# Moving mask arithmetic, transposes and row operations within the order of work of a four-layer attention kernel

## The edit

On TensorE, in each step of layers 0 and 1, the transposes of bank 0 come before the subtractions of banks 2 and 3, those of bank 1 before the input transposes, those of bank 2 before the output projection; ScalarE moves bank 0 out before its third exponential. VectorE makes the self mask one step earlier (`w` 4), the sums of the context one step earlier (5 and 6), and the cross mask at `w` 11, all ahead of the residual.

In the rounds, the transposes of the normalised input (`in`) come before the gate matmuls. In round 1, the transposes of group 2's fused rows (`l_back`) come after round 1's first scores, k's transposes (`kt`, `ks`) after the values, and the normalisation, scale and shift of these rows are on VectorE (`l2_rows`, two fused operations for each of two tiles) where VectorE and GpSimd shared them.

```diff
@@ HALVES[0] @@
-             ("l_gate", 2), ("t0", 0), ("in", 1), ("t1", 0), ("q0", 1), ("q1", 1)),
+             ("in", 1), ("l_gate", 2), ("t0", 0), ("t1", 0), ("q0", 1), ("q1", 1)),
@@ OPENING[1] and SECOND @@
-            (("q2", 1), ("q3", 1), ("kt", 1), ("ks", 1), ("pv0", -1), ("pv1", -1), ("t0", 0), ("out", -1), ("t1", 0),
-             ("l_back", 2)),
+            (("q2", 1), ("q3", 1), ("pv0", -1), ("pv1", -1), ("kt", 1), ("ks", 1), ("t0", 0), ("out", -1), ("t1", 0)),
-        SECOND = (HALVES[0][:5] + (("kt", 1), ("ks", 1)) + HALVES[0][5:], HALVES[1])
+        SECOND = (
+            (("s0", 0), ("s1", 0), ("l_back", 1), ("pv0", -1), ("pv1", -1), ("l_in", 2), ("kt", 1), ("ks", 1), ("k", 2),
+             ("l_text", 2), ("out", -1), ("l_gate", 2), ("t0", 0), ("in", 1), ("t1", 0), ("q0", 1), ("q1", 1)),
+            HALVES[1],
+        )
@@ TensorE, each step w @@
                 subtract_max(w, 1)
+                transpose_probs(w, 0)
                 subtract_max(w, 2)
                 subtract_max(w, 3)
-                transpose_probs(w, 0)
+                transpose_probs(w, 1)
                 if w + 2 < NW:
                     transposes_in(w + 2)
-                transpose_probs(w, 1)
                 if w in (VIS, VIS + 1):
                     pooled_visual(w - VIS)
+                transpose_probs(w, 2)
                 if older:
                     project_out(w - 2)
-                transpose_probs(w, 2)
@@ ScalarE, each step w @@
                 exps(w, 1)
+                evac_pt(w, 0)
                 exps(w, 2)
-                evac_pt(w, 0)
@@ VectorE, each step w @@
+                if w == 4:
+                    self_mask()
+                if w in (5, 6):
+                    visual_sums(w - 5)
+                if w == VIS + 3:
+                    cross_mask()
                 if older:
                     residual(w - 2)
-                if w == 5:
-                    masks()
-                if w in (6, 7):
-                    visual_sums(w - 6)
@@ ScalarE, round 1, first half @@
+            def joining():
+                evac_t3(3)
                 read("l_back", 2)
+                evac_pv3(2)
+                evac_pv3(3)
+                exps3(4)
+                read("l_in", 3)
+                read("kt", 2)
+                read("ks", 2)
+                exps3(5)
+                read("k", 3)
+                read("l_text", 3)
+                sq3(2)
+                rms(2)
+                m_sq(0)
+                read("l_gate", 3)
+                evac_t3(4)
+                read("in", 2)
+                l2_exp(3)
+                evac_t3(5)
+                m_rms(0)
@@ VectorE, round 1, first half @@
+            def joining():
+                smax3(4)
                 l2_stats(2)
+                smax3(5)
+                l2_rows(2)
+                sum3(4)
+                rms_mean(2)
+                sum3(5)
+                read("out", 1)
+                m_rms_mean(0)
+                l2_max(3)
+                rotate_k(3)
+                l2_gate(3)
+                ffn_rows(NG - 1)
@@ GpSimd, round 1, first half @@
+            def joining():
+                l2_rstd(2)
+                probs3(4)
+                rms_power(2)
+                probs3(5)
+                m_rms_power(0)
+                sum_k(3)
+                l2_logits(3)
@@ all three, main loop @@
             opening()
-            for r in ROUNDS[1:-1]:
+            joining()
+            second_half(1)
+            for r in ROUNDS[2:-1]:
```

More of the change, by code:

```diff
@@ L430, in scores @@
                     pe.wait_ge(sm["act_exp"], RG * w)
+                if w == 2 * NG:
+                    pe.wait_ge(sm["m_bias"], 2)
                 if w == NG:
@@ L914, in _ @@
                     cast_selectors()
-                if w == VIS:
+                if w == VIS - 1:
                     vis_mean()
@@ L1094, in opening @@
                 read("l_gate", 2)
-                read("kt", 1)
-                read("ks", 1)
                 l2_exp(2)
@@ L1099, in opening @@
                 evac_pv3(1)
+                read("kt", 1)
+                read("ks", 1)
                 evac_t3(2)
                 l2_tanh(2)
+            def joining():
+                evac_t3(3)
                 read("l_back", 2)
+                evac_pv3(2)
[16 more added lines that the diff above has]
+                m_rms(0)
             def first_half(r):
@@ L1108, in first_half @@
                     evac_t3(2 * n - 1)
-                if 2 <= r < NG - 1:
+                if r < NG - 1:
                     sq3(r + 1)
@@ L1115, in first_half @@
                     exps3(2 * n)
-                if r == 1:
-                    sq3(2)
                 if r + 2 < NG:
                     read("l_in", r + 2)
-                if r == 1:
-                    read("kt", 2)
-                    read("ks", 2)
                 if live:
@@ L1129, in first_half @@
                     read("k", r + 2)
+                if r + 1 < NG:
+                    read("in", r + 1)
                 if 0 <= r - 1 < NG:
@@ L1135, in first_half @@
                     evac_t3(2 * n)
-                if r + 1 < NG:
-                    read("in", r + 1)
                 if r + 2 < NG:
@@ L1292, in halves, with self_mask, cross_mask @@
                 V.tensor_scalar(bgh[:, :], col("bg"), 0.5, None, ALU.mult).then_inc(sm["v_half"], 1)
-            def masks():
+            def self_mask():
                 dve.wait_ge(sm["ld_m"], LD_M)
                 dve.wait_ge(sm["ld_cst"], 16)
-                V.tensor_scalar(bself[:, :, :], mself[:, :, :], 0.0, MASKED, ALU.is_equal, ALU.mult)
+                V.tensor_scalar(bself[:, :, :], mself[:, :, :], 0.0, MASKED, ALU.is_equal, ALU.mult).then_inc(sm["m_bias"], 1)
+            def cross_mask():
                 V.tensor_scalar(bcross[:, :, :], mcross[:, :, :], 0.0, MASKED, ALU.is_equal, ALU.mult).then_inc(sm["m_bias"], 1)
@@ L1664, in first_half @@
                 live = r < NG
-                if 1 <= r < NG - 1:
+                if r < NG - 1:
                     l2_norm(r + 1)
-                if 0 <= r - 2:
-                    read("mg1", r - 2)
-                    read("mu1", r - 2)
+                read("mg1", r - 2)
+                read("mu1", r - 2)
                 if live:
                     smax3(2 * n)
-                if 2 <= r < NG - 1:
+                if r < NG - 1:
                     rms_mean(r + 1)
@@ L1675, in first_half @@
                     smax3(2 * n + 1)
[L1676 to L1679, removed]
+                read("md", r - 2)
                 if live:
@@ L1690, in first_half @@
                     l2_gate(r + 2)
-                if r == 1:
-                    ffn_rows(NG - 1)
             def second_half(r):
```

## The program it belongs to

```python
def attend(q, k, v, mask):                     # 16 heads of 8 features, layers 0 and 1
    s = where(mask == 0, -1e9, q @ k.T / sqrt(8))
    return softmax(s) @ v
x = x + attend(...) @ Wo                                    # layer 0
x = layer_norm(x + attend(x, x, x, tgt_mask) @ Wo)          # layer 1, self
x = layer_norm(x + attend(x, ctx, ctx, src_mask) @ Wo)      # layer 1, cross
x = layer_norm(x + gelu(x @ W1 + b1) @ W2 + b2)             # layer 1, MLP
text = x @ Wt + bt; vis = mean(ctx) @ Wv + bv               # layer 2
a = softmax(2 * sum(text * vis)) * vis
x = layer_norm(x + sigmoid(text @ Wg_t + a @ Wg_v + bg) * a)
h, kv = rms_norm(x), rms_norm(ctx)                          # layer 3
q, k, v = rope(h @ Wq), rope(kv @ Wk), kv @ Wv              # 16 heads of 64, 4 k/v heads
x = x + softmax(q @ k.T / 8 + mask) @ v @ Wo
x = x + (silu(rms_norm(x) @ Wgate) * (rms_norm(x) @ Wup)) @ Wdown
```

## Where the time went without the edit

| | |
|---|---|
| median of 3 runs (lowest, highest) | 493.14 us (489.85, 493.68) |
| profiled execution, its span | 491.76 us, 489.7 us |
| TensorE busy | 448.9 us (92%) |
| VectorE busy | 373.7 us (76%) |
| ScalarE busy | 299.0 us (61%) |
| GpSimd busy | 274.1 us (56%) |
| chain that ended last: TensorE, VectorE, issue | 58%, 21%, 11% |
| mean granted clock of TensorE | 0.988 |

### Profiler output for the unedited kernel

How to read it: one execution, slowest core, us unless ns; L and a number is a source line. 1 busy time by engine, 2 the same in 40 slices (tenths; PEclk the granted TensorE clock), 3 DMA queues, 4 the chain that set the end, 5 groups by cost and what they waited for, 6 DMA issues and landing times.

```text
span 489.7 us, 16997 instructions
## 1 busy us (share of the span) xinstructions
PE 448.9 (92%) x6888; PEld 356.5 (73%) x6888; DVE 373.7 (76%) x925; ACT 299.0 (61%) x726; POOL 274.1 (56%) x333
## 2 busy tenths in 40 slices
PE   5899979999999999989889769999999999999996
PEld 4567656767676676679878647788878787878776
DVE  5698878778898888967789766968777686868453
ACT  1577746767777877666862726565665557553451
POOL 6475866569877787965553456346344544441220
PEclk9999989999999999999999979999999999999999
DMA  8980000000000000000000000000000000000000
GB/s 266 247 260 3 3 2 1 3 2 3 3 4 3 1 4 2 3 1 2 1 1 3 1 1 4 1 12 3 12 3 1 13 2 14 1 13 1 14 1 23
DMA packets 12436, 11.54 MB, mean 24 GB/s; under 512 B 5192, under 2 KB 10312, under 8 KB 12360
## 3 DMA queue, kind: packets, MB, share of 16 engines
q1 hardware_dynamic: 11640, 9.01, 6.9%
q10 hardware_dynamic: 720, 1.45, 0.9%
HBM read 9.42 MB, written 1.05 MB: 21 GB/s over the span
## 4 chain that ended last, share of the span: by engine, by line
PE 58%; DVE 21%; issue 11%; POOL 5%; ACT 4%; DMA 1%; DVEq 0%; POOLq 0%; ACTq 0%
DVE negm L1330 7%; PE ps L761 5%; PE ps L451 5%; PE ps L621 5%; PE ps L637 5%; DVE blocks L1321 5%; PE ps L659 4%; PE ps L469 4%; PE ps L499 2%; PE ps L614 2%; PE ps L535 2%; PE ps L548 2%; PE ps L629 2%; PE ps L784 2%; PE ps L411 2%
## 5 line engine op out<-in xcount | busy, mean ns | idle before, releaser
L1330 DVE TENSOR_REDUCE negm<-ps 128x8 bf16<-128x512 f32 x96 | 59.6, 684 | 25.2 <-PE ps L451 25.2
L862 ACT ACTIVATE p<-ps 128x512 f32<-128x512 f32 x96 | 54.7, 595 | 27.1 <-PE ps L459 25.8
L868 ACT ACTIVATE shared<-ps 128x512 f32<-128x512 f32 x96 | 57.1, 602 | 22.6 <-PE ps L469 21.0
L1865 POOL TENSOR_TENSOR wide<-wide,cv 128x1024 f32<-128x1024 f32 x24 | 45.5, 1896 | 32.2 <-ACT wide L852 32.2
L469 PE MATMUL ps<-cst,p 128*128 128x128 f32 x384 | 59.2, 279 | 0.3 <-ACT shared L868 0.3
L1918 POOL TENSOR_TENSOR probs<-p,rc 128x512 f32<-128x512 f32 x32 | 33.4, 1056 | 43.8 <-DVE rc L1637 43.6
L1792 POOL TENSOR_TENSOR rstd<-veps,neghalf 128x2 f32<-128x2 f32 x40 | 28.8, 721 | 45.0 <-DVE veps L1366 27.9
L469 PEld LDWEIGHTS ps<-cst,p 128*128 128x128 f32 x384 | 45.1, 143 | 12.1 <-issue 9.9
L1076 ACT ACTIVATE late<-ps 128x512 f32<-128x512 f32 x32 | 17.3, 594 | 34.1 <-PE ps L784 34.1
L621 PE MATMUL ps<-shared,wq 128*128 128x256 f32 x128 | 31.3, 386 | 5.2 <-ACT shared L1022 3.3
L459 PE MATMUL ps<-negm,idb 128*128 128x512 bf16 x96 | 29.8, 390 | 4.3 <-DVE negm L1330 4.3
(11 more groups left out here) (222 smaller groups left out, 1158.0 us busy)
## 6 DMA issues: line engine op xcount, KB each, us to landing
late<-in_mask_l SPq DMA_DIRECT2D x2, 512.0 KB, 12.2
result<-x_all SPq DMA_DIRECT2D x7, 128.0 KB, 1.8
x_all<-in_x_tok SPq DMA_DIRECT2D x1, 768.0 KB, 7.0
wide<-in_ctx_t SPq DMA_DIRECT2D x1, 768.0 KB, 8.5
rv<-in_rv ACTq DMA_DIRECT2D x1, 768.0 KB, 7.9
wa<-in_wa SPq DMA_DIRECT2D x1, 512.0 KB, 8.9
w<-in_w SPq DMA_DIRECT2D x2, 256.0 KB, 8.4
wq<-in_wq SPq DMA_DIRECT2D x1, 512.0 KB, 7.4
```

The lines of the kernel that those rows point to most:

```text
L862: A_(p3[:, n % 3, :], ps[:, S_BANK[r], :], ACT.Exp, scale=SC8).then_inc(sm["act_exp"], 1)
L868: A_(pt[:, w % 2, r, :], pt_bank(RG * w + r), ACT.Copy).then_inc(sm["act_pt"], 1)
L1330: V.tensor_reduce(negm[:, n % 4, :], ps[:, S_BANK[r], :].rearrange("p (a k) -> p a k", k=S), AX.X, ALU.max, negate=True).then_inc(sm["dve_ ...
L1865: P.tensor_tensor(r_op[:, w % 2, :, :], k_t[:, w % 2, :].unsqueeze(1).to_broadcast([128, 4, GT]), head_masks.unsqueeze(2).to_broadcast([12 ...
```

## A guess before measuring

TensorE was taken to bound the kernel almost everywhere, busy 448.9 of 489.7 us. Terms 4 + 2 + 4 + 2 = 12 us took 493.1 to 481, called 482 for the ring banks' possible cost; range 475 to 488.5 us.

## On the chip

Change in run time: -3.0%.

The changed kernel takes 478.21 us (median of 4 runs, 476.86 to 478.35); the kernel before took 493.41 us in the same comparison. The ratio is 0.970, with a 95% interval from 0.967 to 0.973: 15.2 us, or 3%, faster. The two profiled executions (491.76 and 478.35 us) are 13.4 us apart; the one of the kernel before was 1.65 us under its median.

The account below looks back on a forecast made before the run.

Parts of the forecast that it names:

- The steps: Layers 0 and 1: bank 1's transposes fill TensorE's 6.1 us wait for VectorE's copy of the values; 4 us won.
- those transposes would now wait some tenths for the third exponential: Steps of layers 0 and 1: ScalarE's third exponential comes one copy later, so bank 2's transposes may wait some tenths of a us.
- The masks: Step 5: both masks, 1.50 and 0.88 us on VectorE, move ahead of residuals into idle time; 2 us won.
- The opening: Round 1's scores run while TensorE stood 3.17 us for group 2's fused rows; query projection about 296.5 us, not 300.48; 4 us.
- The chain that was forecast: Opening's new limit: maxima, statistics, rows on VectorE, squares, input transposes, query projection, the last at about 296.5 us.
- `in` ahead of the gate: Query projection's 0.54 us wait for its input goes in five rounds; 2.5 us at most, 2 counted.
- The 1 us that was kept for the ring of banks: Allowance for what the new order of ring banks may cost: 482 us said instead of 481.
- The case of a slower kernel at 495 us: Bank 2's transposes wait a full exponential each step, VectorE's round 1 list delays softmax: large gains vanish, 0.3 us a step added.

## Afterwards

### Why the prediction held, and which step of it failed

The time of 482 us with a range of 475 to 488.5 was forecast; 478.2 us was measured. The main cause is that TensorE, which is busy 93% of the time, no longer loses time behind late results of other engines in four places: the steps of layers 0 and 1, the masks of step 5, the opening (rounds 0 and 1) and the query projections of the rounds. In the second and third it also ran at a reduced clock before. Put back one at a time, the parts cost 2.7 us (order of the steps), 3.5 us (masks), 3.0 us (order of the opening) and 3.3 us (input transposes, `in`, behind the gate), 12.5 us of 15.2, each a difference of medians whose runs spread by 1.5 to 4.4 us. The traces are sharper: each edit lengthens its own stretch, by 4.5, 3.7, 4.6 and 3.4 us. That is 16.2 us where 12 were forecast. Every part came out larger than its term, and the total still lay near the forecast because two losses of 3.6 us together in the changed kernel's trace, which the forecast did not have, stand against them. So far the closeness of 482 is luck.

**The steps: 4 us forecast, 4.5 us measured, by another mechanism.** This step of the prediction failed, and that its size came near is luck. It said that bank 1's transposes fill TensorE's wait for VectorE's values, 6.1 us in 21 steps. With that move alone the kernel gained nothing (480.7 us, against 480.9 us with none of the moves), and the wait stood one operation later, 6.8 us in 21 steps for VectorE's token transposes. The step's length is set by the last result of VectorE that TensorE needs plus the work that stands behind it; a wait ahead of that only shows slack. By the traces the gain came from taking bank 2's transposes from behind the output projection: from the projection's start to the next scores it was 2.46 us and is 1.95 us. That move was not run without the others. That those transposes would now wait some tenths for the third exponential was right (their weight loads waited 0.34 us in a step). They start at 101.60 us, behind the third exponential that ends at 101.55, and the projection behind them starts 0.41 us after VectorE's result where it was 0.14: so 0.24 us a step was won and not 0.51.

**The masks: 2 us forecast, 3.7 us measured.** The mechanism was right, the term too small. It priced VectorE's delay alone. TensorE stood 3.31 us in one piece with the masks put back, and the granted clock of the ten microseconds about it was 0.83, where the changed kernel has 1.00. The loss at reduced clock was not in the sum. The Trainium skill, page TensorE: Matmul & The Clock Gate, section What's actually happening, says that the default state is throttled and that activity lifts it; the trace agrees: the 64 value matmuls right behind the stand of 3.31 us took 1.94 us, near the level of 1.2 GHz, where they take 1.10 us at 2.4 GHz.

**The opening: 4 us forecast, 4.6 to 5.6 us measured.** From round 0's scores to round 1's query projection it was 41.40 us in the kernel before, 40.42 us with the order of the opening put back and 35.82 us in the changed kernel. The forecast counted 3.17 us of standing for the fused rows and the new chain to the query projection, and placed that at 296.5 us; it came at 290.73 us, so 35.82 us where the forecast meant 37.4 (296.5 - 259.08). The clock of that stretch was read, as 0.89 over 30 us, but not priced; cut finer it was 0.65 and 0.78 in two stretches of 6 us, and is 1.00 now. The wait for the fused rows fell from 3.17 to 0.40 us. Two other waits appeared in its place, 1.01 us for k's rotation and 0.99 us for the query's input. The chain that was forecast (maxima, statistics, rows on VectorE, squares, input transposes, query projection) is in the main the longest chain of the trace, only shorter than it was placed, and between rows and input transposes it also runs through VectorE's sums and GpSimd's probabilities. The engine of scale and shift matters little: with these back on GpSimd the stretch was 0.1 us longer. That the order brings the 4.6 us is shown by putting it back; which of its moves does, is not.

**`in` ahead of the gate: 2 us forecast, 3.4 us measured.** Right mechanism, too small a size, and a slip in the count: five waits of 0.54 us are 2.7 us and not 2.5 at most, and they stand in rounds 1 to 5, while `in` moved in rounds 2 to 6. So four of them went, 2.2 us; round 1's stayed and is 0.99 us. The wait rows named 0.54 us a round and a steady round became 27.80 - 27.03 = 0.77 us shorter. The idle column counts from the modelled end of the last matmul. In the kernel before, the last transposes start at 356.95 us and the four of them take 0.44 us from start to next start, so TensorE had nothing to take from 357.39 to 358.09, which is 0.70 us; the projection's own 8 matmuls then took 1.97 us against 1.89. The Trainium skill, page TensorE: Matmul & The Clock Gate, section Single matmul latency, gives a lone bf16 matmul a fixed part of 398 cycles at 2.4 GHz, 0.166 us. The four fp32 transposes here agree with it: the row gives them 0.60 us, 0.16 us more than the 0.44 us from their start to that of a group right behind them.

**What went the other way.** The 1 us that was kept for the ring of banks was not needed: round 1 to 2 and the rounds after it show no new wait. Two losses were not foreseen, 1.92 us at the start and 1.67 us ahead of round 0, and both hide part of the gain in the profiled pair. They do not follow the edits: with nearly all of the change in place (only the rows' scale and shift back on GpSimd) the start was as short as before, 23.83 us. With the steps, the masks or `in` put back the stretch ahead of round 0 was 56.7 us as before, though of these only the order of the steps reaches into it, with the end of step 23. The last section has both. The case of a slower kernel at 495 us asked for a full exponential of wait (0.6 us) in each step; 0.3 us was seen.

### What to carry to other kernels

A wait in a list is a symptom of the chain that runs through it. Before moving work into it, find the last result of the other engine that the loop needs and count what stands behind that. In this kernel work moved into an earlier wait made the wait reappear at the next result (6.1 us became 6.8 us, nothing gained), and the step became shorter only when work also left the place behind the last result. Where the waiting engine's clock falls after a stand, price the stand with the slow matmuls behind it (here 3.7 us for 2.4 us of mask work), and take a short wait of TensorE as larger than the idle column says, by what the modelled end of the last matmul lies behind its last column (0.54 us named, 0.70 us by starts here). After a change with several parts, cut the traces at the same landmarks: past step 7, stretches that an edit did not touch came out within 0.1 us of each other (but for the one ahead of round 0), where whole runs of one kernel spread by up to 4.4 us.

### What the runs showed of the hardware

**The same stand with and without a slow clock.** Ahead of round 0 TensorE waits 1.46 to 1.48 us and 0.66 us for the two inputs that ScalarE makes in every kernel, and then runs 16 query matmuls. They took 3.69 us in the kernel before and 5.38 us in the changed one. The granted clock of both, the kernel before and then the changed one:

```profile
253.00:256.00 3.00, 2.34 (x12) 2.01 (x11) 2.28 (x10) 2.83 (x6) 1.39 (x2) 1.00 0.00 0
256.00:259.00 3.00, 3.00 (x23) 2.84 (x22) 3.00 (x4) 0.59 (x2) 0.00 (x0) 1.00 0.00 0
```

```profile
247.00:250.00 3.00, 2.34 (x9) 1.79 (x9) 2.02 (x10) 2.69 (x6) 1.39 (x2) 0.77 0.00 0
250.00:253.00 3.00, 3.00 (x11) 2.46 (x10) 2.29 (x3) 0.73 (x2) 0.00 (x0) 0.66 0.00 0
```

The stretch is 56.71 or 56.72 us in five of the eight traces and 58.39 to 58.41 us in three, whatever was edited. The Trainium skill, page TensorE: Matmul & The Clock Gate, section What's actually happening, says that the number of slow matmuls at a kernel's start varies between runs of one kernel. These eight traces are of eight kernels, but the spans of single runs hint that one kernel can do both here too: with `in` put back they were 478.1 us at a mean granted clock of 0.993 (the one traced, without the dip) and 479.7, 479.8 and 479.9 us at 0.989. Where those three lost the time is not shown. Either way 1.7 us of a comparison may be this dip.

**A GpSimd operation that starts just ahead of a VectorE operation holds it up by 1.6 us.** At the start of the changed kernel:

```profile
12.18 0.29 DVE L1303 TENSOR_TENSOR wa<-wa,probs_t 128x128 f32<-128x128 f32 x1
12.24 1.99 POOL L1902 TENSOR_TENSOR wide<-wide,cv 128x1024 f32<-128x1024 f32 x1 [0.42 <-ACT wide L857]
12.39 2.17 DVE L1308 TENSOR_SCALAR wide<-x_all,mv,rstd 128x128 f32<-128x128 f32 x2
```

And in the kernel before:

```profile
12.37 0.60 DVE L1285 TENSOR_SCALAR wide<-x_all,mv,rstd 128x128 f32<-128x128 f32 x2
...
13.16 1.90 POOL L1865 TENSOR_TENSOR wide<-wide,cv 128x1024 f32<-128x1024 f32 x1 [1.35 <-ACT wide L852]
```

Two VectorE operations that take 0.60 us take 2.17 us when GpSimd has started 0.15 us earlier, and the second group of transposes waits 3.0 us for them. Six of the seven traces after the change show it, at these or at the operation ahead of them (0.29 us then takes 1.90 us); the seventh, with the rows' scale and shift back on GpSimd, does not, and its start is as short as that of the kernel before (23.83 against 24.02 us). What goes with it in all eight traces is the speed of the two context matmuls ahead of it: they took 1.06 us in the kernel before and in that seventh, and 0.59 us in the six. In the changed kernel ScalarE's copy and with it GpSimd then came 0.9 us sooner. Faster matmuls made a slower start. The wait of 3.0 us has a second cost: over 10 to 20 us the granted clock is 0.66 in the changed kernel and 1.00 in the kernel before. From 10 to 12 us the granted clock is given as 1.00 in both, so what slowed those two matmuls stays open. The Trainium skill, page SBUF — State Buffer, section SBUF: two separate sides, says that a GpSimd operation and a VectorE operation that needs the second pair of ports (by its mode, or by two inputs in SBUF against a GpSimd operation that reads SBUF) share that pair under an exclusive lock, and that whichever starts first holds it for its whole instruction. The rows agree: VectorE's two operations end at 14.56 us, 0.33 us after GpSimd's.
